# Two layers' attention in one program of 64 slots

**Profile.** How to read it: one execution, slowest core, us unless ns; L and a number is a source line. 1 busy time by engine, 2 the same in 40 slices (tenths; PEclk the granted TensorE clock), 3 DMA queues, 4 the chain that set the end, 5 groups by cost and what they waited for, 6 DMA issues and landing times. The chain is left out here.

```text
span 1551.3 us, 21115 instructions
## 1 busy us (share of the span) xinstructions
PE 1335.9 (86%) x7315; PEld 651.9 (42%) x7327; DVE 958.2 (62%) x1649; ACT 850.9 (55%) x1489; POOL 421.0 (27%) x639
## 2 busy tenths in 40 slices
PE   7989874799999999999638999999998799980398
PEld 4545430233434334333314544555544344430287
DVE  5343425688887887883229777776773343997632
ACT  3434330576676777777214655556564444869431
POOL 0000000013443444344623333333232000656300
PEclk9999985899999999999758999999998899995599
DMA  8665647232342433434230143333420000316032
GB/s 276 237 235 202 237 168 175 73 91 64 89 128 75 112 99 97 123 90 125 63 135 2 46 105 102 97 107 104 125 71 29 14 0 0 163 81 244 27 105 85
DMA packets 87914, 170.73 MB, mean 110 GB/s; under 512 B 14585, under 2 KB 49156, under 8 KB 86276
## 3 DMA queue, kind: packets, MB, share of 16 engines
q1 hardware_dynamic: 87812, 169.42, 35.4%
HBM read 108.27 MB, written 60.31 MB: 109 GB/s over the span
## 5 line engine op out<-in xcount | busy, mean ns | idle before, releaser
L1195 DVE TENSOR_REDUCE b_neg_max<-b_score 128x1 f32<-128x512 f32 (+3 forms) x864 | 538.8, 662 | 199.4 <-PE b_score L790 109.4
L1004 ACT ACTIVATE b_probs<-b_exp 128x512 f32<-128x512 f32 (+1 forms) x864 | 462.7, 583 | 297.0 <-PE b_exp L813 296.3
L790 PE MATMUL b_score<-k_stack,q_stack 97*128 97x512 bf16 (+3 forms) x1024 | 360.1, 357 | 47.5 <-issue 20.9
L813 PE MATMUL b_exp<-q_stack,k_stack 100*128 100x512 bf16 (+3 forms) x1024 | 344.9, 344 | 20.0 <-DMA q_stack<-b_max_rows 14.9
L834 PE MATMUL b_av<-b_probs,values 128*17 128x512 f32 (+3 forms) x2048 | 229.5, 520 | 2.9 <-POOL b_probs L1089 1.6
L790 PEld LDWEIGHTS b_score<-k_stack,q_stack 97*128 97x128 bf16 x1024 | 101.1, 99 | 281.5 <-DVE b_neg_max L1195 143.0
L1110 POOL CAST b_max_parts<-b_neg_max 128x16 bf16<-128x16 f32 x64 | 12.6, 196 | 549.8 <-DVE b_neg_max L1195 549.0
L813 PEld LDWEIGHTS b_exp<-q_stack,k_stack 100*128 100x128 bf16 x1024 | 99.9, 99 | 103.3 <-ACT b_probs L1004 27.1
L1089 POOL TENSOR_SCALAR_AFFINE_SELECT b_probs<-b_probs 128x512 f32<-128x512 f32 x96 | 63.1, 657 | 198.1 <-ACT b_probs L1004 197.7
L793 PE MATMUL b_score<-diag_qk,minus_big 128*128 128x128 bf16 x512 | 115.5, 227 | 0.0
L1737 PE MATMUL f_down<-f_w_downT,f_tmp 128*128 128x256 f32 x384 | 85.8, 388 | 4.6 <-DVE f_tmp L1414 4.6
(11 more groups left out here) (209 smaller groups left out, 1779.2 us busy)
## 6 DMA issues: line engine op xcount, KB each, us to landing
q_stack<-s_q SPq DMA_DIRECT2D x384, 64.0 KB
s_k<-a_part_k SPq DMA_DIRECT2D x48, 256.0 KB, 4.4
k_stack<-s_k SPq DMA_DIRECT2D x64, 192.0 KB
s_up<-f_up SPq DMA_DIRECT2D x6, 1536.0 KB, 5.1
s_va<-a_va SPq DMA_DIRECT2D x16, 544.0 KB, 4.0
values<-s_va SPq DMA_DIRECT2D x16, 544.0 KB, 4.1
a_mask_q<-mask_in SPq DMA_DIRECT2D x8, 1024.0 KB, 7.4
k_stack<-s_k SPq DMA_DIRECT2D x64, 128.0 KB
```

The costliest lines, as they stand in the source:

```text
L790: mm = pe.matmul(o, q, KS[half][0:R_MAX, h, 0:w], start=True, stop=not general)
L813: mm = pe.matmul(o, k, QS[half][0:NSTACK, h, q0:T], start=True, stop=not general)
L1004: nc.scalar.activation(probs[kc][:, h0:h0 + m, q0:T], exp_bank[n % RINGS][:, 0:m * w].rearrange("p (h n) -> p h n", h=m), ACT.Exp).then_in ...
L1195: nc.vector.tensor_reduce(neg_max[u][:, qt, h0:h0 + m], score_bank[n % RINGS][:, 0:m * w].rearrange("p (h n) -> p h n", h=m), AX.X, ALU.ma ...
```

**Old kernel.**

- time, median of 3: 1550.6 us (1548.69 to 1552.26)
- the profiled execution: 1552.98 us, its span 1551.3 us
- TensorE busy: 1335.9 us (86%)
- VectorE, ScalarE, GpSimd busy: 958.2, 850.9, 421.0 us

**Computes.**

```python
x = x + L0_xattn(layernorm(x), ctx, ctx, mask)      # softmax attention under a random 0/1 mask
x = x + L0_ffn(layernorm(x))                        # x rounded to 8 bits, ternary weights, bias
x = x + L1_xattn(layernorm(x), ctx, ctx)            # causal: keys j < i
x = x + L1_ffn(layernorm(x))                        # gated, block-quantized weights, one scale for all batches
```

**Modification.** The two phases become one block with slots 0 to 63; slots 32 to 63 are layer 1's, with the causal widths. Semaphores that counted per phase are doubled or count on. TensorE's branch now covers slots -2 to 31 only, and one common piece follows it. What layer 0 still owes its last batches runs in layer 1's slots. The feed-forward's weights are loaded at slot 41, quantized in slots 42 to 50 and transposed in slots 46, 48 and 52. To fit in SBUF, several layer-0 tiles lie in `normed`, and `part` lies in a tile of the feed-forward's weights. GpSimd's work behind the slots is dealt over the quarters of a slot.

```diff
-def attention_phase(nc, dram, scratch, const, w, layer, stacks, normed=None, tops=None, ffn=None):
+def attention_phase(nc, dram, scratch, const, w, normed, tops, ffn):
...
-            part = sb("part", [P, PARTS, DC, T], BF16)
+        part = ffn.turned_to["down"][:, :, :].rearrange("p f d -> p (f d)").bitcast(BF16).rearrange("p (i c n) -> p i c n", i=PARTS, c=DC)
...
+        XB, XN, XN2, X2 = (room(i, TT) for i in (1, 2, 3, 4))
+        XT, full = (room(i, DC) for i in (5, 6))
...
-        LAST = NB * G - 1
+        LAYER = NB * G
+        LAST = 2 * LAYER - 1
         RING = 2 * G
-        LEAD = RING - 1 if layer == 0 else G
+        LEAD = RING - 1
...
+        def behind(t):
+
+            n = t - 1 - G
+            return n // LAYER, n // G % NB, n % G
...
+        QUANTIZE = {42 + n // 2: [m for m in range(18) if m // 2 == n // 2] for n in range(18)}
+        FFN_TURNS = {46: (0, 1, 2), 48: (3, 4, 5), 52: (6, 7, 8)}
+        FFN_LOAD = 41
...
+                if t == FFN_LOAD:
+                    sp.wait_ge(x_stored[0], 16 * NB)
+                    ffn.load(sp)
...
             pe.wait_ge(preset, PRESETS)
-            if layer == 0:
-                pe.wait_ge(rows_set, ROWS_SET)
-            if causal:
-                program(False)
-            else:
-                flag = pe.value_load(const["general"][0:1, 0:1])
-                with pe.If(flag > 0):
-                    program(True)
-                with pe.Else():
-                    program(False)
+            pe.wait_ge(rows_set, ROWS_SET)
+            flag = pe.value_load(const["general"][0:1, 0:1])
+            with pe.If(flag > 0):
+                program(True, SLOTS[:LAYER + 2])
+            with pe.Else():
+                program(False, SLOTS[:LAYER + 2])
+            program(False, SLOTS[LAYER + 2:])
...
+            def slot(t):
+                l, b, j = behind(t)
+                e = of_before(t)
+                if there(t + 1):
+                    split(t + 1)
                 for kc in range(TT):
-                    if causal and there(t, t):
+                    if there(t) and layer_of(t) == 1:
                         cut(t, kc)
-                    if causal and kc == 0 and j == 1 and is_batch(b):
-                        root(b)
-                if layer == 0:
-                    after(b, j)
+                    if l == 1 and j == 1 and kc == 0:
+                        root(1, b)
+                    if l == 0:
+                        after(b, j, kc)
+                    if e is not None:
+                        queries(e, j, kc)
...
-            attention_phase(nc, dram, scratch, const, w, 0, (QS, KS, VA, stack_landed, values_landed))
         normed = sb("normed", [P, NB, TT * D], F32)
         weights = FfnWeights(nc, ctx, dram, const, normed)
-        attention_phase(nc, dram, scratch, const, kept, 1, (QS, KS, VA, stack_landed, values_landed), normed, kept["tops_x"], weights)
+        attention_phase(nc, dram, scratch, const, w, normed, tops_x, weights)
         right.close()
```

More of the change, by code:

```diff
@@ L557, in attention_phase, with room @@
         less_mean = sb("less_mean", [P, TT], F32)
-        if layer == 0:
[L559 to L565, removed]
-            part = sb("part", [P, PARTS, DC, T], BF16)
[L567 to L572, removed]
+        less_magic = sb("less_magic", [P, 1], F32)
+        part = ffn.turned_to["down"][:, :, :].rearrange("p f d -> p (f d)").bitcast(BF16).rearrange("p (i c n) -> p i c n", i=PARTS, c=DC)
+        def room(i, c):
+            return normed[:, i, :].rearrange("p (c n) -> p c n", c=c)
+        XB, XN, XN2, X2 = (room(i, TT) for i in (1, 2, 3, 4))
+        XT, full = (room(i, DC) for i in (5, 6))
+        XQT = normed[:, 7, 0:TT * D // 2].bitcast(BF16).rearrange("p (c n) -> p c n", c=DC)
+        preset, rows_set = sem("preset"), sem("rows_set")
+        stack_landed = [[sem(f"stack_landed{i}{g}") for g in range(G)] for i in range(2)]
+        values_landed = [sem(f"values_landed{i}") for i in range(2)]
         masks_landed = [sem(f"masks_landed{i}") for i in range(2)]
@@ L602, in attention_phase @@
-        EXP_FILLS = [(kc, h, shared[TT - 1 - kc] if causal else 1) for kc in range(TT) for h in range(0, 4, shared[TT - 1 - kc] if causal else 1)]
-        FILLS = len(MAX_FILLS)
-        def fill_of(fills, s):
+        after_full, by_act, by_dve, x_landed, x_stored, ln_stat, ln_var, ln_root, ln_out = (
+            [sem(f"{n}{l}") for l in range(2)] for n in ("after_full", "by_act", "by_dve", "x_landed", "x_stored", "ln_stat", "ln_var", "ln_root", "ln_out"))
+        var_out = sem("var_out")
+        query_full, query_out, x_biased, x2_biased, quantized, q_stored, clipped = (
+            sem(n) for n in ("query_full", "query_out", "x_biased", "x2_biased", "quantized", "q_stored", "clipped"))
@@ new lines, in attention_phase, with there @@
+        rest_out, second_out, third_out = sem("rest_out"), sem("second_out"), sem("third_out")
+        topped = sem("topped")
+        NF = (8, 4)
+        NA = ND = (4, 2)
+        NQ = 4
+        NLN = (2, 1)
+        LAYER = NB * G
+        LAST = 2 * LAYER - 1
+        RING = 2 * G
+        LEAD = RING - 1
+        STEPS = 4 * TT
+        PRESETS = 3
+        ROWS_SET = 16 * 4
+        NLOADS = 10
+        SLOTS = range(-2, LAST + 10)
+        TURN_MAX, TURN_OUT = 5, 10
+        def there(t):
+            return 0 <= t <= LAST
@@ new lines, in layer_of @@
+        def layer_of(t):
+            return t // LAYER
+        widths, MAX_FILLS, EXP_FILLS = [], [], []
+        for layer in range(2):
+            widths.append([P * (n + 1) if layer else T for n in range(TT)])
+            shared = [{P: 4, 2 * P: 2}.get(x, 1) for x in widths[layer]]
+            MAX_FILLS.append([(qt, h, shared[qt]) for qt in range(TT) for h in range(0, 4, shared[qt])])
+            EXP_FILLS.append([(kc, h, shared[TT - 1 - kc]) for kc in range(TT) for h in range(0, 4, shared[TT - 1 - kc])])
@@ L607, in fill_of @@
+        def fill_of(fills, t, s):
+            fills = fills[layer_of(t)]
             n = [f for f, (tile, h, m) in enumerate(fills) if tile == s // 4 and h <= s % 4 < h + m][0]
             return n, s % 4 - fills[n][1], fills[n][2]
[L610 to L618, removed]
-        LAST = NB * G - 1
@@ L620, in attention_phase @@
-        RING = 2 * G
-        LEAD = RING - 1 if layer == 0 else G
[L622 to L630, removed]
-        SLOTS = range(-2, LAST + 10)
-        TURN_MAX, TURN_OUT = 5, 10
-        def run(eng, slot):
-            for t in SLOTS:
-                slot(t, t, 0)
@@ L676, in attention_phase, with does, of_before @@
-        if layer == 1:
-            nc.clear_and_free_semaphores(const["first_sems"])
+            f = sum(tile <= kc for tile, h, m in EXP_FILLS[layer_of(t)]) - 1
+            return exp_fill["exp", t, f] + 1
+        def behind(t):
+            n = t - 1 - G
+            return n // LAYER, n // G % NB, n % G
+        def does(layer, b, t):
+            return behind(t)[0] == layer and 0 <= b < NB
+        def of_before(t):
+            l, b, j = behind(t)
+            n = NB * l + b - 1
+            return n if 0 <= n < NB else None
@@ L681, in _, with fetch_stacks @@
         def _(sp):
-            def fetch_stacks(b, half, g):
-                q, k = scratch["q"][NB * layer + b], scratch["k"][NB * layer + b]
+            def fetch_stacks(n, g):
+                q, k, half = scratch["q"][n], scratch["k"][n], n % 2
                 h0, h1 = 4 * g, 4 * g + 4
@@ L717, in slot @@
[L717 to L726, removed]
@@ L727, in slot @@
-                if j == 1 and layer == 1 and is_batch(b):
-                    wait_apart(sp, by_dve, ND * (b + 1))
-                    sp.dma_start(rows(dram["out"], b), X1[:, :, :]).then_inc(x_stored, 16)
-                if j == 3 and layer == 0 and earlier(b):
-                    wait_apart(sp, third_out, b)
-                    for p in range(PARTS):
-                        sp.dma_start(dealt_rows(scratch["q"][NB + b - 1][p]), part[:, p, :, :].rearrange("p c n -> p (c n)")).then_inc(q_stored, 16)
@@ L734, in slot @@
-                if j == 2 and is_batch(b) and not (known(b) and b == NB - 1):
-                    if layer == 0:
-                        wait_apart(sp, x_biased, 2 * b + 1)
-                    else:
-                        wait_apart(sp, by_dve, ND * (b + 1))
-                    sp.dma_start(XL[:, :, :], rows(x_source, b + 1)).then_inc(x_landed, 16)
-            def rows(x, b):
-                return x[b].rearrange("(t p) d -> p t d", p=P)
-            def constant_row(name, n):
-                d = scratch[name]
-                return bass.AP(d.tensor, d.offset, [[0, n], [0, H], [1, T]])
@@ L749, in _ @@
-            x_source = dram["x"] if layer == 0 else dram["out"]
-            if layer == 0:
-                fetch_stacks(0, 0, 0)
-                for half in range(2):
```

(262 more changed lines are left out.)

415 lines of the change are left out of this document (178 added, 237 removed).

**Outcome.** Faster: a run takes 3.7% less time than it did.

The changed kernel takes 1492.22 us (median of 4, 1489.6 to 1495.19) where the kernel before takes 1550.41 us (now of 4): a ratio of 0.9625, 95% interval 0.9604 to 0.9646, 58 us less. The profiled executions have spans of 1551.3 and 1490.8 us, 60.5 us apart; that is the difference that the traces can divide up.

The account below looks back on a forecast made before the run. TensorE was taken to set the time in both layers' steady slots, with a seam between them. From 1550.6 us, less 58 (seam) and 2.5 (quantizing), plus 6 (stalls and jump): 1496 us, 8 times in 10 between 1484 and 1512 us.

Parts of the forecast that it names:

- The sum: Whole kernel: 1550.6 us less 58 for the seam, less 2.5 for quantizing, plus 6 given back, 1496 us.
- the seam: Between layer 0's last and layer 1's first exponential: 85 us without advance; booked as 83 - 25 = 58 us gained.
- the work and stalls given back: Layer 1's slots: TensorE's 25 us of moved work, plus 3 to 5 us of stalls on GpSimd's moved work.
- the jump: TensorE leaving its branch mid-stream, formerly hidden in the drain: 1 to 3 us allowed, priced by no row.
- 25 us of TensorE's work: Old stretch 742 to 825 us: TensorE's busy time scaled to full clock, 18.4 + 6.9 us, moves into filled slots.
- 6.9 us were booked for the refill: Second part of the old seam: TensorE's 13.77 us at clock 0.50, scaled to full clock.
- 18.4 us were booked: First part of the old seam: TensorE's 28.32 us at clock 0.65, scaled to full clock.
- Quantizing spread over nine slots: Layer 1's slow first slots, VectorE busy 22.56 of 25 us quantizing weights: spreading it saves 2 to 3 us.
- GpSimd's leftovers between the causal cuts: Some eight slots: GpSimd's 33.42 us of old tail, in order between cuts TensorE's weighting awaits, stalls 3 to 5 us.
- The rival: Ten shared slots: GpSimd or SyncE delay maxima or cuts, TensorE at half clock; some 1565 us, chance of slower 0.04.

**Why the prediction was right.**

Forecast was 1496 us, 1484 to 1512; measured 1492.22 us. The main cause of the gain is the one it named: layer 1's slot 32 follows slot 31 directly. Slot to slot the distance there fell from 100.92 to 16.34 us, and with the drained seam put back alone, in the same merged program, the kernel took 1535.53 us, 43 us more. That the total came so near is in part luck. The sum forecast 54.5 us; the spans differ by 60.5 us. Against the sum, the seam was 2 us larger, the work and stalls given back 7 us less, the jump 2 us less and the end 4 us shorter, while the weights' work cost 9 us more.

- *The seam holds 85 us in which no slot advances, and they go.* Right: 85.5 us between the layers' exponentials before, 0.5 after. The sum took 83 us.
- *25 us of TensorE's work, scaled from the seam's busy time by its clock, come back.* Right in mechanism, a little large in size. Layer 0's last exponential came 4.3 us later, as the maxima of slots 32 and 33 are now made ahead of it; 6.9 us were booked for the refill, and TensorE had been busy only 20.28 of 22.36 us there (718.44 to 740.80 us). Layer 1's slots up to 41 took 17.9 us longer than in the run with the drained seam, with TensorE busy 16.4 us more; 18.4 us were booked. Together that is 22.2 us. With layer 0's leftovers in these slots done twice the kernel took 1506.58 us, 14.4 us more for 14.1 us more of TensorE's busy time.
- *Quantizing spread over nine slots gives 2 to 3 us.* This step failed: the weights' work cost 6.6 us net. Leaving layer 1's first slots it gave 6.6 us up to slot 41, of which 4.8 are TensorE's busy time, mainly the transposes, and 1.8 idle time. But from slot 41 to 54 it cost 13.2 us, which the sum had put at nothing. In slots 42 to 50 the quantizing stands in VectorE's queue ahead of the row maxima that TensorE's banks wait for: 10.0 us of waits where 2.6 were. With the quantizing cut to one block of 48 the kernel took 1482.33 us, 9.9 us less, and the waits were 2.2 us. The prediction counted what the work took in its old place and not what it would push aside in the new one.
- *GpSimd's leftovers between the causal cuts cost 3 to 5 us.* Too much: TensorE waited 2.6 us for GpSimd in these slots and was idle 5.05 us, where the run with the drained seam had 3.54. The 1.5 us are part of the 17.9 us above. The dealing of this work over the quarters of a slot was not tested by itself, so how much it helps stays open.
- *The jump out of the branch costs 1 to 3 us.* Not seen: TensorE's matmuls on either side of the branch's end, at 743.45 and 744.43 us, follow one another without idle time. The form without the mask ran, which stands directly ahead of the common piece, so the cost of a jump there was not tested.
- *Not foreseen.* The meeting of the engines at the block's end, with the store and reload around it and a slow refill, was part of the 85 us but is a cause of its own: the drained seam without it is 20 us shorter. And 4.3 us came behind the slots: 2.8 us from the gated feed-forward, whose code didn't change (below), and 1.5 us just ahead of it, unexplained.

The rival, that the shared slots would be held up by GpSimd or SyncE and TensorE fall to half clock, didn't occur: the granted clock was 1.00 throughout them. Its price of 1565 us doesn't follow from its own terms either: ten slots of 12 us more, 120 us, against 83 us of seam make about 1588 us.

So, in spans: 85.0 us of seam gone and 6.6 us of the weights' work out of the early slots; 22.2 us given back to layer 0's leftovers and the refill, 13.2 us to late quantizing and transposes; 4.3 us less at the end. That is 60.5 us.

**What to carry to other kernels.**

A drained pipeline between two phases is priced by the distance from the last to the first instruction that must advance, less the bottleneck engine's busy time in it scaled to its full clock; here 25 us were booked that way and 22 us paid, stalls included. Measure such a price against a run in which only the overlap is undone: against the kernel before, other work that left the same slots would have hidden 6.6 us of it. Small work of another engine is not free to move: in a full slot it delays whatever stands behind it in its engine's queue, so look for what the bottleneck waits for there. And a total that comes out right is to be checked term by term: here one term was 9 us too good, and several others were too bad by more than that.

**What the hardware showed that was not expected.**

From its first ScalarE instruction on, the feed-forward ran 2.8 us shorter with the same instructions. The stage that multiplies its two halves, from VectorE's first product to ScalarE's next stage (1404.66 to 1458.28 us before, 1348.49 to 1398.75 us after), is 3.4 us shorter; what lies ahead of it is 1.5 us longer and what follows 1.0 us shorter, and these two weren't looked into. VectorE's product of two SBUF tiles there, next to GpSimd's like instruction (4.5 us long), takes 1.23 us or over 5, by which of the two starts first. VectorE in the kernel before:

```profile
1410.34 1.23 DVE L1666 TENSOR_TENSOR f_hidden<-f_hidden,f_up 128x1024 f32<-128x1024 int32 x1 [3.20 <-ACT f_up L1405]
...
1416.39 5.27 DVE L1666 TENSOR_TENSOR f_hidden<-f_hidden,f_tmp 128x1024 f32<-128x1024 int32 x1 [1.37 <-ACT f_tmp L1405]
```

GpSimd's instruction had begun 0.33 us ahead of the second:

```profile
1416.06 4.52 POOL L1680 TENSOR_TENSOR f_hidden<-f_hidden,f_tmp 128x2048 int32<-128x2048 int32 x1
```

In the kernel after, VectorE's starts 0.04 us ahead of GpSimd's, keeps its 1.23 us and GpSimd's pair takes 5.6 us each:

```profile
1359.85 1.23 DVE L1676 TENSOR_TENSOR f_hidden<-f_hidden,f_tmp 128x1024 f32<-128x1024 int32 x1 [1.01 <-ACT f_tmp L1415]
```

```profile
1359.89 11.26 POOL L1690 TENSOR_TENSOR f_hidden<-f_hidden,f_tmp 128x2048 int32<-128x2048 int32 x2
```

In the kernel before VectorE stays behind from there on and its later products take 2.3 us. The page "SBUF — State Buffer" of the Trainium skill (section "Who interferes with whom") says that a VectorE instruction with two SBUF inputs contends with a GpSimd instruction that reads SBUF, over a shared pair of ports that works as an exclusive lock, and that the order of issue decides who waits. The rows agree in the main: 5.27 us is near 1.23 plus the 4.2 us that GpSimd's instruction still had to run. The three experiments' profiles have the shorter form too (336.6 to 336.8 us from the feed-forward's first ScalarE instruction to the end); only the profile of the kernel before has the longer. That the order of start at that one instruction makes the stage's 3.4 us was read from the traces and not tested.
